# A decoder layer with eight fetch buffers, the residual added in the expert slots, earlier blank rows and projections four tiles further ahead

### What is the reference?

```python
# self attention, per token s: 16 heads of 16 features attend to each other
q, k, v = (x @ w.T for w in (wq, wk, wv))          # (b, s, 16, 16)
scores = einsum('bshd,bstd->bsht', q, k) / sqrt(HD)
attn = einsum('bsht,bstd->bshd', softmax(scores), v)
x = layernorm(x + attn.reshape(b, s, 256) @ wo.T)

# cross attention: scores clipped to +-50, softmax over the 128 context tokens
delta = rs * (softmax(clip(mask(q2 @ k2.T / sqrt(HD)))) @ v2 @ Wo.T + bo)
x = layernorm(x + layernorm(delta) * ln_gamma + ln_beta)

# experts: two of eight per token, weights normalised over the two
w, idx = top_k(softmax(x @ router_w), 2); w = w / w.sum()
y_e = (silu(x @ gate[e]) * (x @ up[e])) @ down[e]
x = layernorm(x + sum_k w_k * y_idx_k)
```

### What was edited?

The fetch buffers xg become eight, and a fetch waits only for the output of the slot eight back; the output buffers o_sb become four. A slot's output now adds the fetched x2 row to the weighted expert output. The weights are no longer halved, so the two rows of a token sum to twice the result, and the last norm takes four times the epsilon. The copy x2_all and its matmul in the final sums go. The blank rows are placed after tile 14 is ranked, two blocks for each expert, and the last scatter waits for them. The projections run eight tiles ahead of tD instead of four: tiles 0 to 3 alone at the start, tiles 4 and 6 (tX) beside the normal ones in the first steps. The first eight transposed inputs have their own buffer.

```diff
+NX = 8
 NB = 6
+PRE = 8
+ALONE = 4
+NO = 4
+        xT_pre = sb("xT_pre", [P, PRE, KC, P])
-        x2_all = sb("x2_all", [P, B, D])
-        xg = [sb(f"xg{i}", [P, DW]) for i in range(NB)]
+        xg = [sb(f"xg{i}", [P, DW]) for i in range(NX)]
...
-        FIRST, LAST = 2, B - 4
+        FIRST, LAST, LAST_O = 2, B - 9, B - 3
         def tiles(j):
-            return [t if 0 <= t < B else None for t in (j + 4, j + 3, j + 2, j + 1, j, j - 1)]
+            p, c, x = {-3: (-1, -1, -1), -2: (5, -1, 4), -1: (7, 5, 6)}.get(j, (j + 8, j + 7, -1))
+            return [t if 0 <= t < B else None for t in (p, c, x, j + 3, j + 2, j + 1, j, j - 1)]
...
-            row = engine.value_load(rest[0:1, e:e + 1], min_val=0, max_val=(E - 1) * REGION * P + B * P)
-            engine.dma_start(xs.rearrange("n p d -> (n p) d")[bass.ds(row, P)], blank[:, e]).then_inc(rest_kept, 16)
+            row = engine.value_load(rest[0:1, e:e + 1], min_val=0, max_val=(E - 1) * REGION * P + (B - 1) * P)
+            engine.dma_start(xs.rearrange("n p d -> (n p) d")[bass.ds(row, 2 * P)].rearrange("(r p) d -> p r d", p=P),
+                             blank[:, e].unsqueeze(1).to_broadcast([P, 2, DW])).then_inc(rest_kept, 16)
...
# SyncE
-                if tE is not None:
-                    sp.wait_ge(x2_done, tE + 1)
-                    sp.dma_start(x2_all[:, bass.ds(tE, 1)].rearrange("p o d -> p (o d)"), x2
-                                 ).then_inc(x2_kept, 16)
...
-            for e in range(0, E, 2):
+            for e in range(E):
                 clear_rest(sp, e)
             sp.wait_ge(n_slots, 1)
-            sp.wait_ge(rest_kept, 16 * E)
...
-                b = s % NB
-                if s >= NB:
-                    sp.wait_ge(xgT_done, s - NB + 1)
-                    sp.wait_ge(y_out, s - NB + 1)
+                b = s % NX
+                if s >= NX:
+                    sp.wait_ge(y_out, s - NX + 1)
...
# TensorE, in a step: scores of tQ
-                        pe.wait_ge(v_out, tQ + 2)
+                        pe.wait_ge(v_out, ALONE if tC is None else tC + 1)
...
+                if tX is not None:
+                    pe.wait_ge(xT_loaded, 16 * (PRE - ALONE + 1))
+                    pe.wait_ge(qk_out, tX)
+                    for m in range(2 * KC):
+                        ins = project(K, tX, m)
+                    ins.then_inc(qk_done, 1)
+                    project_v(S3, tX)
...
+                    if isinstance(tE, int) and tE == B - 2:
+                        for k in range(TOP):
+                            nc.tensor.matmul(S2[:, E:2 * E], ones_b[:], seen[:, k], start=(k == 0),
+                                             stop=(k == TOP - 1))
...
# TensorE, ahead of the steps
+            for t in range(ALONE):
+                if t == 1:
+                    pe.wait_ge(l_pre, 16 * (ALONE - 1))
+                if t >= 2:
+                    pe.wait_ge(qk_out, t - 1)
+                for m in range(2 * KC):
+                    ins = project((K, W)[t % 2], t, m)
+                ins.then_inc(qk_done, 1)
+                if t >= 2:
+                    pe.wait_ge(v_out, t - 1)
+                project_v((Y, S3)[t % 2], t)
...
# TensorE, final sums
-                nc.tensor.matmul(sum_banks[b][:, 0:D], ident[:], x2_all[:, t], start=True, stop=False)
                 for k in range(TOP):
-                    ins = nc.tensor.matmul(sum_banks[b][:, 0:D], ident[:], yy[n][:, k], start=False,
+                    ins = nc.tensor.matmul(sum_banks[b][:, 0:D], ident[:], yy[n][:, k], start=(k == 0),
                                            stop=(k == TOP - 1))
...
# ScalarE (keep_qk and keep_v: wait for the last store, copy a bank, issue the store)
+            for t in range(ALONE):
+                if t == ALONE - 1:
+                    step(*tiles(-3))
+                keep_qk((K, W)[t % 2], t)
+                keep_v((Y, S3)[t % 2], t)
+            step(*tiles(-2))
...
# GpSimd
-                    nc.gpsimd.tensor_scalar(den[:], second[:], 1.0, 2.0, ALU.add, ALU.mult).then_inc(w_step, 1)
+                    nc.gpsimd.tensor_scalar(den[:], second[:], 1.0, None, ALU.add).then_inc(w_step, 1)
...
+                    if isinstance(tE, int) and tE == B - 1:
+                        pool.wait_ge(rest_kept, 16 * E)
...
# VectorE
+                    if isinstance(tE, int) and tE == B - 2:
+                        nc.vector.tensor_tensor(rest[:], S2[0:1, E:2 * E], base_f[0:1], ALU.add).then_inc(n_step, 1)
...
-                nc.vector.tensor_scalar(yg[s % NB][:], y_banks[b][:, 0:D], xg[s % NB][:, D + 1:DW], None, ALU.mult
-                                        ).then_inc(y_out, 1)
+                g = xg[s % NX]
+                nc.vector.scalar_tensor_tensor(yg[s % NB][:], y_banks[b][:, 0:D], g[:, D + 1:DW], g[:, 0:D],
+                                               ALU.mult, ALU.add).then_inc(y_out, 1)
```

More of the change, by code:

```diff
@@ L202, in decoder_layer @@
         rstd3 = [sb(f"rstd3{i}", [P, 1]) for i in range(2)]
-        o_sb = [sb(f"o_sb{i}", [P, D]) for i in range(NB)]
+        o_sb = [sb(f"o_sb{i}", [P, D]) for i in range(NO)]
         T = bank("T")
@@ L215, in decoder_layer @@
         xgT_banks, gu_banks, hT_banks, y_banks = (T, Y), (W, U), (X, K), (S2, S3)
-        l_wqkv, l_bias, l_cross, l_attw, l_router, l_experts = (sem("l_" + n) for n in (
-            "wqkv", "bias", "cross", "attw", "router", "experts"))
+        l_pre, l_wqkv, l_bias, l_cross, l_attw, l_router, l_experts = (sem("l_" + n) for n in (
+            "pre", "wqkv", "bias", "cross", "attw", "router", "experts"))
         xT_loaded, ctxT_loaded, x_loaded = (sem(n) for n in ("xT_loaded", "ctxT_loaded", "x_loaded"))
-        qk_kept, v_kept, a_kept, x2_kept, spare_kept = (sem(n) for n in (
-            "qk_kept", "v_kept", "a_kept", "x2_kept", "spare_kept"))
+        qk_kept, v_kept, a_kept, spare_kept = (sem(n) for n in (
+            "qk_kept", "v_kept", "a_kept", "spare_kept"))
         q_loaded, k_loaded, v_loaded, attn_loaded, q_paired = (sem(n) for n in (
@@ L224, in decoder_layer @@
         sorted_x = sems("sorted_x", TOP)
[L225 to L229, removed]
+        xg_loaded, y_kept = sems("xg_loaded", NX), sems("y_kept", NB)
+        stored = sems("stored", NO)
+        c_fill, c_ident, c_iota, c_ones, c_seen, c_spare, c_U = (
+            sem("c_" + n) for n in ("fill", "ident", "iota", "ones", "seen", "spare", "U"))
         c_idents, c_ids, c_block, c_parity, c_masks, c_vones = (sem("c_" + n) for n in (
@@ L263, in decoder_layer, with input_of @@
             "ln3_step", "pow3", "o_done", "sum_done", "w_step", "w_done", "off_done"))
-        FIRST, LAST = 2, B - 4
+        FIRST, LAST, LAST_O = 2, B - 9, B - 3
         def tiles(j):
-            return [t if 0 <= t < B else None for t in (j + 4, j + 3, j + 2, j + 1, j, j - 1)]
+            p, c, x = {-3: (-1, -1, -1), -2: (5, -1, 4), -1: (7, 5, 6)}.get(j, (j + 8, j + 7, -1))
+            return [t if 0 <= t < B else None for t in (p, c, x, j + 3, j + 2, j + 1, j, j - 1)]
+        def input_of(t):
+            return xT_pre[:, t] if isinstance(t, int) and t < PRE else xT_in
         def after(t, n):
@@ L292, in _ @@
         def _(sp):
-            sp.dma_start(xT_in[:], xT[0]).then_inc(xT_loaded, 16)
+            sp.dma_start(xT_pre[:, 0], xT[0]).then_inc(l_wqkv, 16)
             sp.dma_start(wqkv_sb[:, :, 0:2 * D], wqkv[:, :, 0:2 * D]).then_inc(l_wqkv, 16)
             sp.dma_start(wqkv_sb[:, :, 2 * D:3 * D], wqkv[:, :, 2 * D:3 * D]).then_inc(l_wqkv, 16)
+            for t in range(1, ALONE):
+                sp.dma_start(xT_pre[:, t], xT[t]).then_inc(l_pre, 16)
             sp.dma_start(wo_sb[:], wo).then_inc(l_attw, 16)
@@ L302, in _, with step @@
             sp.dma_start(ctxT_in[:], ctxT[0]).then_inc(ctxT_loaded, 16)
-            for dst, src in ((wq2_sb, wq2), (wo2_sb, wo2)):
-                sp.dma_start(dst[:], src).then_inc(l_attw, 16)
-            def step(tP, tO, tQ, tB, tD, tE):
-                if tE is not None:
-                    sp.wait_ge(x2_done, tE + 1)
-                    sp.dma_start(x2_all[:, bass.ds(tE, 1)].rearrange("p o d -> p (o d)"), x2
-                                 ).then_inc(x2_kept, 16)
+            def step(tP, tC, tX, tO, tQ, tB, tD, tE):
                 if tO is not None:
@@ L346, in step @@
                     sp.dma_start(attn[:], one(da, tQ).rearrange("o p d -> (o p) d")).then_inc(attn_loaded, 16)
-                if tP is not None and exists(tP + 1):
+                if tP is not None and exists(tP + 1) and after(tP, PRE):
                     sp.wait_ge(qk_done, tP + 1)
@@ L356, in expert_weights @@
                              ).then_inc(spare_kept, 16)
-            step(*tiles(-4))
+            sp.wait_ge(c_masks, 2 + NJ)
+            sp.wait_ge(c_vones, 1)
+            step(*tiles(-3))
+            for t in range(ALONE, PRE):
+                sp.dma_start(xT_pre[:, t], xT[t]).then_inc(xT_loaded, 16)
```

(150 more changed lines are left out.)

### Where does the old version spend its time?

How to read it: one execution, slowest core, us unless ns; L and a number is a source line. 1 busy time by engine, 2 the same in 40 slices (tenths; PEclk the granted TensorE clock), 3 DMA queues, 4 the chain that set the end, 5 groups by cost and what they waited for, 6 DMA issues and landing times.

```text
span 438.0 us, 11435 instructions
## 1 busy us (share of the span) xinstructions
PE 351.6 (80%) x3383; PEld 278.4 (64%) x3383; DVE 230.8 (53%) x803; ACT 195.7 (45%) x489; POOL 145.8 (33%) x237
## 2 busy tenths in 40 slices
PE   3367799999999999999999886963098888894893
PEld 3355488787687687778778765632076666673682
DVE  4023356656656755765765766454134454543373
ACT  1123565664565565555555555430044444442142
POOL 7001022342342343243243335233114444444142
PEclk9889999999999999999999999865579999998698
DMA  7446554655666676675775343011434454442782
GB/s 229 109 92 117 102 90 89 139 117 138 174 130 136 167 135 137 163 149 122 170 154 87 97 96 74 13 38 36 135 84 123 121 144 124 128 130 81 224 281 72
DMA packets 145759, 54.13 MB, mean 124 GB/s; under 512 B 107232, under 2 KB 140512, under 8 KB 145728
## 3 DMA queue, kind: packets, MB, share of 16 engines
q1 hardware_dynamic: 128688, 35.49, 38.3%
q10 hardware_dynamic: 13632, 8.92, 6.4%
q0 software_dynamic: 3408, 9.34, 6.0%
HBM read 29.68 MB, written 21.94 MB: 118 GB/s over the span
## 4 chain that ended last, share of the span: by engine, by line
PE 36%; issue 19%; DVE 13%; DMA 12%; POOL 9%; SPq 5%; ACT 3%; DVEq 1%; POOLq 0%; ACTq 0%
DMA xg<-xs 6%; PE W L459 4%; PE K L482 4%; POOL xs L926 4%; PE K L485 3%; PE U L419 3%; POOL rstd L900 2%; PE U L664 2%; PE W L664 2%; PE K L426 2%; PE Y L439 2%; DVE ex L978 2%; POOL rstdx L900 2%; DMA dqk<-qks 2%; PE S L495 2%
## 5 line engine op out<-in xcount | busy, mean ns | idle before, releaser
L900 POOL TENSOR_TENSOR rstd<-ve,neg_half 128x1 f32<-128x1 f32 x48 | 30.0, 624 | 143.3 <-DVE ve L1012 117.8
L958 POOL DMA_INDIRECT yd<-yg,to x39 | 37.4, 959 | 55.7 <-DVE to L1194 54.5
L426 PE MATMUL K<-xT_in,wqkv_sb 128*128 128x128 f32 x256 | 38.1, 294 | 8.8 <-DMA wqkv_sb<-wqkv_dram 6.7
L426 PEld LDWEIGHTS K<-xT_in,wqkv_sb 128*128 128x128 f32 x256 | 33.0, 200 | 13.8 <-issue 10.9
L926 POOL DMA_INDIRECT xs<-x_pair,place x32 | 32.2, 1005 | 27.5 <-DVE place L1064 20.2
L439 PE MATMUL Y<-k_blk,q_pairs 128*32 128x128 f32 x512 | 34.3, 417 | 8.0 <-DMA k_blk<-dqk 5.9
L419 PE MATMUL U<-ex,v 128*17 128x128 f32 x512 | 25.9, 285 | 12.3 <-DVE ex L978 12.1
L978 DVE TENSOR_SCALAR ex<-ex,ex_top 128x512 f32<-128x512 f32 x64 | 29.3, 480 | 5.4 <-ACT ex L726 5.4
L439 PEld LDWEIGHTS Y<-k_blk,q_pairs 128*32 128x32 f32 x512 | 21.6, 126 | 15.1 <-ACT q_pairs L714 6.4
L1067 DVE BATCH_NORM_STATS2 stx<-X 128x6 f32<-128x256 f32 x16 | 6.9, 433 | 43.1 <-PE X L575 43.1
L419 PEld LDWEIGHTS U<-ex,v 128*17 128x17 f32 x512 | 13.9, 101 | 21.3 <-DVE ex L978 12.5
(11 more groups left out here) (203 smaller groups left out, 876.2 us busy)
## 6 DMA issues: line engine op xcount, KB each, us to landing
xg<-xs SPq DMA_DIRECT2D x39, 129.0 KB, 2.3
dqk<-qks ACTq DMA_DIRECT2D x16, 256.0 KB, 3.9
yy<-yd SPq DMA_DIRECT2D x16, 256.0 KB, 3.7
xT_in<-xT_dram SPq DMA_DIRECT2D x16, 128.0 KB, 2.1
x_in<-x_dram SPq DMA_DIRECT2D x16, 128.0 KB, 2.3
ctxT_in<-ctxT_dram SPq DMA_DIRECT2D x16, 128.0 KB
dv<-vs ACTq DMA_DIRECT2D x16, 128.0 KB, 3.0
q_heads<-dqk SPq DMA_DIRECT2D x64, 32.0 KB, 2.0
```

The costliest lines, as they stand in the source:

```text
L426: ins = nc.tensor.matmul(K[:, P * m:P * m + P], wqkv_sb[:, c, P * m:P * m + P], xT_in[:, c], start=(c == 0), stop=(c == KC - 1))
L900: return nc.gpsimd.tensor_tensor(o, i, neg_half[:], ALU.pow)
L958: nc.gpsimd.indirect_dma_start(out=yd.rearrange("n p d -> (n p) d"), out_offset=bass.IndirectOffsetOnAxis(ap=to[b][:], axis=0), in_=yg[b][ ...
```

### How fast was the old version?

| | before |
|---|---|
| median of 3 runs | 440.59 us |
| the profiled execution's own time | 439.92 us |
| its span | 438.0 us |
| TensorE matmul busy | 351.6 us (80%) |
| VectorE busy | 230.8 us (53%) |
| ScalarE busy | 195.7 us (45%) |
| GpSimd busy | 145.8 us (33%) |
| TensorE busy, 0 to 35 us (fill) | 17.06 us |
| TensorE busy, 90 to 270 us (steady steps) | 167.05 us of 180 |
| TensorE busy, 300 to 316 us (from routing to the first slot) | 2.62 us of 16 |
| TensorE busy, 345 to 400 us (slots) | 48.23 us of 55 |

### What was expected?

The prediction took TensorE to carry the kernel for most of the span, with each stage having its own limit. Its terms, -7 - 4 - 5 - 3 + 4 = -15 us, led to 426 us, range 416 to 436.

### Faster or slower?

The kernel now needs 3.5% less time.

The changed kernel takes 424.85 us (median of 4 runs, 423.47 to 425.31), beside 440.32 us for the kernel before (4 runs, 438.55 to 441.5). The ratio is 0.9647, with a 95% interval of 0.9607 to 0.9687.

A forecast was written before the change was run, and what follows sets the result against it.

The forecast's parts named there:

- Slots: Expert slots: eight buffers issue each fetch two slots sooner, longer than TensorE's waits of 4.4 and 3.3 us; about -7 us.
- Blank rows: Before the first fetch: blanks written a tile ahead leave only the last scatter and slot table in front; -4 us.
- Final sums: Final sums: dropping two matmuls on x2 saves about 0.43 us a tile, 6.9 us for 16; counted as -5 us.
- VectorE and the loads come next: Final sums: VectorE and the loads become the limits there, so -5 us is counted.
- Attention steps: Attention tiles: four more steps become light, without projections, at 0.6 to 1 us each; -3 us.
- Fill: Start: projections move here, four tiles are kept one after the other, first scores wait for the fourth tile's values; +4 us.
- strongest way to a slower kernel: First steps 15 us longer, slots trade fetch waits for a ScalarE and VectorE chain; 446 us; slower by over 1%: 0.05.

### Why the prediction came out as it did

The forecast was 426 us, and 424.85 was measured. The sum was right and several of its terms were not: the gain of the expert slots was forecast 8.3 us too small, and the other terms together 7.3 us too favourable. That the total came so close is luck.

The main cause of the measured outcome is the two more fetch buffers. Put into the kernel before, with nothing else of the change, they brought it to 425.19 us, and the changed kernel with six buffers again took 439.76 us. They turn the expert slots (39 blocks of 128 rows, each fetched and run through an expert), 85.9 us long, into a stage of 70.5 us.

- **Slots, forecast -7 us, measured -15.3.** The prediction took TensorE's matmuls to stand idle for 4.4 and 3.3 us behind fetches, and held that a fetch issued two slots sooner hides these waits. The mechanism was right; the shown waits as the size were not. That was the mis-sized term. TensorE's idle time in the slots fell by 8.1 us (from 85.85 - 73.03 to 70.52 - 65.77), and its busy time by another 7.3 us for the same 349 matmuls. Their own listed times fell by only 3.5 us of that (94.2 to 90.7 in sum); the rest is that back to back they overlap more. The Trainium skill, in "Perfetto Trace Analysis", section "Identifying the Most-Contended Engine", says that matmul busy time is no good measure of how near TensorE is to its limit, and that MFU (the arithmetic done as a share of the peak) and the busy share of weight loads serve instead. The trace agrees as to the weight loads: in the slots the matmuls' share rose only from 85% to 93%, that of the weight loads from 63% to 80%. The weight loads' waits behind fetches were also the larger ones, 12.8 us, and fell to 0.7. The safer way to the size is the period: a round from fetch to fetch of 6.15 us over three slots, against the 1.62 us that TensorE needs, gives (2.05 - 1.62) x 39, about 17 us.
- **Blank rows, forecast -4 us, measured -2.8.** The prediction took the blanks' write out of the chain and left the last scatter and the slot table in front of the fetch. So it was in this profile: from the last router product to the second slot's fetch it took 13.2 us before (303.19 to 316.41) and 10.2 after (308.30 to 318.49). But it was a near thing. In the profiles of the five other kernels with early blanks, their write (3.25 to 3.66 us) stands in the chain, the last scatter waits for it, and the same way takes 10.5 to 11.0 us. No run isolated this part.
- **Final sums, forecast -5 us, measured -2.8.** The two matmuls on x2 went, but the step "VectorE and the loads come next" named the wrong engine. ScalarE needs 1.04 us a tile and had to wait 4.3 us for stores, since the change had also cut the output buffers from six to four. With six again, the stage took 29.0 us, 4.8 less than before the change, which is the forecast size.
- **Attention steps, forecast -3 us, measured -2.8.** A step without projections lasts 15.3 us instead of 16.0.
- **Fill, forecast +4 us, measured +7.6.** Here the prediction missed what decided. It said that four tiles stored one after the other would hold back the first scores, which wait for the fourth tile's values. TensorE did stand 2.7 us at that wait, but the scores ended at 24.0 us, no later than before, as the loads of their heads were issued 3.4 us earlier (13.33 against 16.76 us). What held the fill was VectorE, which stood until 30.2 us at a wait for four broadcast loads that the change issues later. With these loads issued first, the changed kernel took 417.84 us instead of 424.85, and its first output projection came 5.6 us earlier. What is then left of the longer fill fits the forecast step, though no run isolates it: TensorE waits 4.95 us for the fourth tile's values, the first maximum over scores starts at 26.13 us, against 22.69 in the changed kernel with the old projections, and the first output projection comes 3.3 us later than there.

The prediction's strongest way to a slower kernel (446 us) was that the start lengthens by 15 us and the slots merely trade their waits for fetches for a chain through ScalarE and VectorE. It did not come about. The fill did lengthen, by half of the 15 us, but the slots run at TensorE's pace.

### What carries over to other kernels?

Size a buffer count by the round that it closes: follow the chain from one fetch to the next that it admits, count how many units of work lie between, divide, and compare with the busiest engine's time per unit; here 6.15 us over 3, 4 and 5 slots is 2.05, 1.54 and 1.23 us, against TensorE's 1.62, and 6, 7 and 8 buffers gave 86.3, 73.4 and 70.5 us. The seventh brought most of it; the eighth still brought 2.9 us, as with seven single fetches of 3 to 4 us stood in the chain. The Trainium skill, in "Perfetto Trace Analysis", section "Optimization Strategy", says that the same gap repeated on the engine that should be saturated can mean too few buffers; the trace of the kernel before agrees, with a fetch in the chain mostly every 6 to 7 us. When a change moves loads in a start-up, look at which engine's stream stands at a wait for them, and what stands behind it in that stream: a load of 0.5 KB for a constant, issued behind larger ones, held the first tile for about 6 us.

### What had not been expected of the hardware

In the changed kernel the first of the final sums run at the lower of TensorE's two clock levels (1.2 GHz; the granted clock is 0.50 from 393.71 to 399.17 us, right behind a wait of 6.5 us for the last scatter and the first load), and four matmuls then take 1.71 us, beside 0.86 at the higher level. The same stands in the kernel before, where the granted clock is 0.50 from 407.11 to 411.50 us and 1.71 us was listed for the first tile's four. The work taken out of this stage was therefore dearer at its start than in its later tiles: the first two tiles' pairs on x2 took 1.19 and 0.85 us, and a later one 0.43.
